# Attention values from one fp32 transpose of a plain copy of the projection

## What was changed

In the form `small` ScalarE writes a third thing from the projection's bank, a plain fp32 copy `q`, ahead of `H`. A `V` job then waits for `q` in place of `L`, and makes each tile with one fp32 transpose of `q` in place of two accumulating fp32r matmuls of `H` and `L` with the identity. `H` and `L` are made as before. A 32-column tensor `ctx_side` is added to the memory of the form `full`, which these inputs don't use.

```diff
+        self.keeps_q = split and self.C <= 540
...
+            if f.keeps_q:
+                keep("q", [P, 2, f.C], F32)
...
                         cols = slice(half * H, half * H + H)
+                        if f.keeps_q:
+                            nc.scalar.copy(t["q"][:, g % 2, cols], MB[bank][:, 0:H]).then_inc(q_kept, 1)
                         nc.scalar.copy(t["H"][:, g % 2, cols], MB[bank][:, 0:H]).then_inc(hi_done, 1)
...
                         g, part = arg
-                        pe.wait_ge(lo_done, 2 * (PAIRS * b + g) + 2)
+                        pe.wait_ge(q_kept if f.keeps_q else lo_done, 2 * (PAIRS * b + g) + 2)
                         for i in range(min(4, NT - 4 * part)):
                             cols = tile_cols(4 * part + i)
+                            if f.keeps_q:
+                                last = nc.tensor.transpose(mb[:R, P * i:P * i + P], t["q"][:, g % 2, cols],
+                                                           identR[:].bitcast(F32))
+                                continue
                             nc.tensor.matmul(mb[:R, P * i:P * i + P], t["H"][:, g % 2, cols], identR[:],
                                              start=True, stop=False)
                             last = nc.tensor.matmul(mb[:R, P * i:P * i + P], t["L"][:, g % 2, cols], identR[:],
```

More of the change, by code:

```diff
@@ L351, in attention_kernel @@
         exp_done, xT_kept, hi_done, v_kept = sem("exp_done"), sem("xT_kept"), sem("hi_done"), sem("v_kept")
+        q_kept = sem("q_kept")
         xbar_kept, w_kept, ct_kept = sem("xbar_kept"), sem("w_kept"), sem("ct_kept")
@@ L456, in attention_kernel @@
             else:
+                keep("ctx_side", [P, 32], F32)
                 over = ExitStack()
```

## What the kernel has to compute

```python
def _L0_cond_ref(x, mask, Wq, Wo):      # NH = 8, dk = 64
    xt = jnp.transpose(x, (0, 2, 1))
    q = xt @ Wq.T
    qh = q.reshape(B, T, NH, dk).transpose(0, 2, 1, 3)
    scores = scale * jnp.einsum('bhqd,bhkd->bhqk', qh, qh)
    cmask = mask[:, None, None, :]
    rmask = mask[:, None, :, None]
    logits = (scores * cmask + (1.0 - cmask) * NEG) * rmask
    attn = jax.nn.softmax(logits, axis=-1)
    ctx = jnp.einsum('bhqk,bhkd->bhqd', attn, qh)
    ctx = ctx.transpose(0, 2, 1, 3).reshape(B, T, D)
    out = ctx @ Wo.T
    return jnp.transpose(out, (0, 2, 1))
x = x + _L0_cond_ref(x, cond_2048, L0_cond_Wq, L0_cond_Wo)
```

## The kernel as it stood

| what | value |
|---|---|
| median of 3 runs (range) | 1604.44 us (1604.06 to 1607.05) |
| the profiled execution, its span | 1601.72 us, 1599.9 us |
| TensorE matmul busy (PE) | 1526.0 us, 95% |
| VectorE busy (DVE) | 1189.8 us, 74% |
| ScalarE busy (ACT) | 852.9 us, 53% |
| GpSimd busy (POOL) | 1340.2 us, 84% |
| PE busy from 400 to 500 us | 98.59 us |
| ScalarE waiting for score matmuls, in all | 356.8 us |
| VectorE waiting for max-score matmuls, in all | 244.5 us |
| VectorE waiting in `L` for `H` of ScalarE | 13.2 us in 4 waits |
| mean granted TensorE clock | 0.984 of full |

### Profiler output for the unedited kernel

How to read it: one execution, slowest core, us unless ns; L and a number is a source line. 1 busy time by engine, 2 the same in 40 slices (tenths; PEclk the granted TensorE clock), 3 DMA queues, 4 the chain that set the end, 5 groups by cost and what they waited for, 6 DMA issues and landing times. The chain is left out here.

```text
span 1599.9 us, 33099 instructions
## 1 busy us (share of the span) xinstructions
PE 1526.0 (95%) x10956; PEld 1215.0 (76%) x10956; DVE 1189.8 (74%) x2676; ACT 852.9 (53%) x2061; POOL 1340.2 (84%) x1078
## 2 busy tenths in 40 slices
PE   5889999999999999999999999999999999999985
PEld 4668787777878777787777878778787877877763
DVE  4586787878778787877878787787877778787763
ACT  4335555565555556555555556556555555645451
POOL 3466889898998989889898988989898898988885
PEclk9879999999999999999999999999999999999998
DMA  4433454454544445444445544444544444443411
GB/s 137 104 78 90 101 126 103 129 124 110 127 105 122 107 130 123 111 120 112 116 112 130 124 106 119 114 119 113 129 121 108 116 118 119 112 125 93 113 58 55
DMA packets 93810, 179.09 MB, mean 112 GB/s; under 512 B 24704, under 2 KB 24832, under 8 KB 93632
## 3 DMA queue, kind: packets, MB, share of 16 engines
q1 hardware_dynamic: 64448, 109.71, 29.7%
q0 software_dynamic: 29184, 67.17, 14.8%
HBM read 36.77 MB, written 33.55 MB: 44 GB/s over the span
## 5 line engine op out<-in xcount | busy, mean ns | idle before, releaser
L977 DVE TENSOR_REDUCE small_mxp<-max_scores 108x1 f32<-108x270 f32 x1280 | 547.0, 435 | 267.2 <-PE max_scores L1218 244.5
L827 ACT ACTIVATE small_Pt<-scores,small_kbias 108x270 f32<-108x270 f32 x1280 | 550.5, 482 | 362.2 <-PE scores L1237 356.8
L640 POOL TENSOR_TENSOR small_Pacc<-small_Pacc,small_Pt 108x540 f32<-108x540 f32 x384 | 518.8, 1351 | 119.7 <-ACT small_Pt L827 113.2
L1218 PE MATMUL max_scores<-small_ops 128*108 128x270 f32 x1280 | 417.0, 332 | 17.1 <-DVE small_mxp L977 15.4
L1249 PE MATMUL ctx_psum<-small_Pt,small_V 108*64 108x270 f32 x2560 | 314.0, 392 | 0.0
L1009 DVE RECIPROCAL small_rsum<-small_rsum 128x67 f32<-128x67 f32 (+1 forms) x512 | 240.7, 532 | 70.3 <-ACT small_rsum L763 67.1
L1218 PEld LDWEIGHTS max_scores<-small_ops 128*108 128x108 f32 x1280 | 220.1, 174 | 86.6 <-issue 42.1
L1234 PE MATMUL scores<-small_ops 128*108 128x270 f32 x1280 | 271.0, 292 | 2.7 <-ACT small_Pt L827 2.7
L1249 PEld LDWEIGHTS ctx_psum<-small_Pt,small_V 108*64 108x64 f32 x2560 | 185.0, 138 | 107.9 <-issue 1.6
L1237 PE MATMUL scores<-small_ops 128*108 128x270 f32 x1280 | 265.4, 289 | 0.0
L1234 PEld LDWEIGHTS scores<-small_ops 128*108 128x108 f32 x1280 | 192.9, 174 | 21.8 <-issue 8.8
(11 more groups left out here) (130 smaller groups left out, 2386.9 us busy)
## 6 DMA issues: line engine op xcount, KB each, us to landing
small_ops<-small_H SPq DMA_DIRECT2D x512, 135.0 KB, 2.5
small_ops<-small_L SPq DMA_DIRECT2D x256, 135.0 KB, 2.5
small_ops<-small_mrow SPq DMA_DIRECT2D x128, 2.1 KB
small_xg<-x_rows,small_idx POOLq DMA_INDIRECT x80, 3.8
small_xtail<-x_rows,small_idx POOLq DMA_INDIRECT x80, 4.8
out_rows<-small_xtail,small_idx POOLq DMA_INDIRECT x80, 3.9
out_rows<-small_xg,small_idx POOLq DMA_INDIRECT x80, 3.8
wqT_sb<-wqT SPq DMA_DIRECT2D x1, 1024.0 KB, 5.4
```

What stands on the lines that cost most here:

```text
L640: nc.gpsimd.tensor_tensor(acc, other, t["Pt"][:R, p0], ALU.add).then_inc(pacc_step, 1)
L827: nc.scalar.activation(t["Pt"][:R, (NT * s + k) % f.NP, half, :], ST[(2 * (NT * h + k) + half) % 3][:R, 0:H], ACT.Exp, bias=t["kbias"][:R, ...
L977: nc.vector.tensor_reduce(t["mxp"][:R, h % 2, m // 2, m % 2:m % 2 + 1], MX[m % 2][:R, 0:H], AX.X, ALU.max).then_inc(mx_red, 1)
L1218: nc.tensor.matmul(MX[m % 2][:R, 0:H], ops[:, OPA, tile_cols(m // 2)], ops[:, OPB, half_cols(m % 2)], start=True, stop=True).then_inc(mx_r ...
```

## On the chip

The kernel needs nearly the same time, 0.41% less.

Over 13 runs of each kernel the changed one takes 1600.28 us (1596.66 to 1604.64) and the one before 1606.71 us (1602.22 to 1610.83). The ratio is 0.9959, with a 95% interval of 0.9948 to 0.9971: 6.4 us faster, not 21 us.

What follows compares the result with a forecast made beforehand. The prediction took TensorE to bound the kernel and summed 28 us from transposes plus 2 for the wait for L, less 7 for VectorE and 2 for the copy, to about 21 us saved: 1583 us, between 1573 and 1597.

Steps and rivals of the forecast that it cites:

- TensorE bounds the kernel, so its work comes off the end: Whole kernel: TensorE is busy 98.59 of 100 us; work removed shortens the run unless another engine is late just there.
- Eight matmuls of 0.1 us become four transposes of 0.09 to 0.107 us, 27 to 32 us in all, and the wait for L of 3 us goes too: Value jobs on TensorE: each of 320 tiles saves 0.085 to 0.1 us; the 3.0 us wait for L also goes.
- VectorE takes back a quarter, about 7 us, at the pair that has a visible wait: One of four pairs per batch, where TensorE idles 0.62 us for VectorE's maximum: about 7 us of saving lost.
- The copy costs another 2 us: ScalarE's 128 added copies delay H, L, the projection's bank release and VectorE's maxima: 2 us taken off the saving.
- The sum: Whole kernel: 28 + 2 - 7 - 2, about 21 us saved, giving 1583 us.
- The rival that I gave a small chance: At 128 projections TensorE waits out the whole copy, 49 us against 28 saved: about 1625 us; chance of slower 0.05.

## Afterwards

### Why the prediction was wrong: the saving was nearly right, what it gives back was not

**Main cause.** The change does take some 24 us off TensorE's own work: steps of the table in which nothing waits are 0.31 to 0.39 us shorter where values are made. But TensorE then waits for ScalarE, and in part for VectorE, at or just behind the very steps where the values are made, and gets 6.4 us. Two numbers show it. With ScalarE's plain copy left out, and so one reason for its lateness gone, the gain grew from 6.4 to 13.8 us. With the copy kept, but with VectorE's two passes over one output tile and ScalarE's exponentials of two steps cut to 8 columns, the gap to the kernel before with the same cuts grew from 6.4 to 12.4 us.

**TensorE bounds the kernel, so its work comes off the end.** Half right. It is busy 98.59 of 100 us before, but the others stand right behind it at several steps. The total busy shares (ScalarE 53%) say nothing about that; ScalarE is idle in other steps.

**Eight matmuls of 0.1 us become four transposes of 0.09 to 0.107 us, 27 to 32 us in all, and the wait for L of 3 us goes too.** Too high: about 24 us, 0.08 us for a tile and nothing for the fifth tile at head 0. The 0.36 us for four transposes of the tokens ran from the first of them to the next matmul. In it stand three distances of 0.093 us and a last one of 0.03 us, and the matmul behind is followed later for it (0.19 us in place of 0.125). With 128 columns the transposes start 0.109 us apart, at the upper end of the estimate, and the matmuls that they replace took 0.19 us for a tile, as predicted. The wait for L stayed: in the changed kernel TensorE still waits 2.2 us for L and 0.6 us for the copy ahead of the values, at the start of the kernel above all. So a term of 30 us measured 24. The Trainium skill, page Perfetto Trace Analysis, section Transposes, advises the transpose in place of a standard matmul. This case's trace agrees as far as one fp32 transpose (0.109 us) takes less than the two fp32r matmuls that it replaces (0.19 us); against a single one of them (0.095 us) it has no advantage.

**VectorE takes back a quarter, about 7 us, at the pair that has a visible wait.** This is the step that failed. The four pairs were judged by the idle time that the trace before shows, 0.62 us behind one value job of head 6. That place took back only 0.1 us of the 0.39 us saved there, and the idle time became 0.66 us. Most was given back at two places with no idle time listed before. At head 4 the fifth value tile needs the output tile's bank, which came free at 778.21 us and was used at 778.30. With the work of VectorE and ScalarE there cut, the tile came 0.06 us earlier, so there was no slack at all in front of a saving of 0.4 us, and all of it is lost, 6 us in the whole kernel. At head 5 the second score matmul of a step came 0.25 us behind the exponential that frees its bank; in the changed kernel the distance is 0.05 us, and 0.35 of 0.40 us are lost. An engine that arrives exactly on time shows no wait. In numbers this term should have been about 10 us (24 less the 13.8 that arrived without the copy), and with the next one some 18 us were given back where 9 were forecast.

**The copy costs another 2 us.** Mis-sized, and its way was wrong. It costs 7 us in the changed kernel (ratio 0.9914 without it, 0.9959 with it), and 3 us when added alone to the kernel before. The prediction put the cost on H, L and the projection's bank coming late. With the copy moved behind H and read out of SBUF, so that these three are early again, the kernel took 1606.59 us, slower than 1600.28 us. What the copy delays are the exponentials behind it in ScalarE's queue (they start 0.90 us after their scores before, 1.18 us after them with the copy), and with three score banks the scores wait for them.

**The sum.** 24 saved, less 7 for the copy, less 10 for the engines that were just behind, gives 7 us; 6.4 us were measured. The last two terms are differences of measured times, so this sum tests nothing. The stretches of a batch do: of 1.5 us saved, 0.40 us are lost at head 4, 0.35 at head 5, 0.17 at head 1, 0.10 at head 6, 0.08 at head 7 and 0.02 at head 0, 1.1 us together, and 0.47 us arrive. The rival that I gave a small chance, that TensorE waits out the whole copy 128 times (49 us), was far off: the copy hurts at two or three steps of a batch.

**At head 4 the waits stand in a row.** No single one of them explains the loss. Making the last tile a step later gave nothing (1601.38 us). Cutting VectorE's second pass brought 0.13 us a batch more in the changed kernel than before. Cutting the first pass too moved the wait, with no gain (1597.08 against 1596.41 us), to the bank that ScalarE empties only after the exponentials. Only with these shortened as well did the step give (2.82 to 2.67 us).

**What stays open.** Copy left out and work cut together wasn't run, so it isn't shown that all of the 24 us can be had. At head 7 a batch is 0.08 us longer, and 0.17 us without the copy, 2.6 us in all; what takes it there wasn't tested. In 4 of 13 batches of the changed kernel the last step before head 6 is 0.4 to 0.7 us longer. The scores behind it need what a DMA of L brings, and in three of the four this landed 1.4 to 1.7 us into a step of 1.5 us, in the others at 1.0 us or before (but for one that landed at 1.6 us without a delay). Whether that is the cause wasn't tested.

### What to carry to other kernels

Before pricing a saving on the busiest engine, take for each place not the waits that the trace shows but the slack: when does what the next instruction needs come free, and when is it used today. A saving larger than that slack is cut to it, also where no wait is visible. And read the saving itself over a whole step, not up to the next instruction (24 us against 28.8 here). And an instruction added to a half idle engine is priced at the steps where its queue is full just ahead of something that the busy engine needs; a test that adds it to the kernel before alone underrates it (3 us against 7 us here).

### What the runs showed of the hardware that I had not expected

Cutting VectorE's second pass (two SBUF inputs, SBUF output) from 512 to 8 columns didn't make it as short as that: its mean was 0.36 us with that pass alone cut and 0.88 us with both passes cut, though the first pass, out of PSUM and also of 8 columns, took 0.22 us. Groups of the changed kernel with both cut:

```profile
L1086 DVE SCALAR_TENSOR_TENSOR small_xg<-small_w,small_inv,small_xg 108x8 f32<-108x8 f32 x15 | 13.2, 878 | 0.5
L1082 DVE SCALAR_TENSOR_TENSOR small_xg<-misc,small_valid,small_xg 108x8 f32<-108x8 f32 x15 | 3.2, 216 | 0.0
```

GpSimd's timeline of the same kernel shows what it waited for:

```profile
775.81 1.35 POOL L646 TENSOR_TENSOR small_Pacc<-small_Pacc,small_Pt 108x540 f32<-108x540 f32 x1
```

This addition ends at 777.16, and the pass that began at 776.28 ends at 777.18; with the second pass alone cut it began at 776.91, and ended at 777.28, when GpSimd's addition ended at 777.24. With both passes cut it ends 0.03 us after GpSimd's addition in all 15 batches, with the second alone in 14 of 15. So the 8 columns last as long as GpSimd's operation does. The Trainium skill, page SBUF — State Buffer, section SBUF: two separate sides, describes it: VectorE and GpSimd share a port pair that one of them holds for a whole instruction, also against a VectorE instruction with two SBUF inputs. The trace agrees, with 0.88 against 0.22 us. For the experiments it means that cutting the second pass alone freed VectorE by 0.5 us, not 0.9 us, and that with both passes cut only the first one became shorter.

Two of ScalarE's copies out of one PSUM bank, 385 ns each, start 0.28 us apart, so the added one costs the queue 0.28 and not 0.385 us; with a wait between them they start 0.42 us apart.

fp32 transposes with 108 moving columns start 0.093 us apart and with 128 columns 0.109 us. The matmul behind the last of a group starts 0.03 us after it, and the one behind that 0.19 to 0.21 us later (0.16 us behind fp32r matmuls with the identity). So the distance from a group of transposes to the next matmul is less than the group costs.
